# Two transformer blocks on one core: register loads, row weights and scatter waits in the expert stage

**Profiler page.** How to read it: one execution, slowest core, us unless ns; L and a number is a source line. 1 busy time by engine, 2 the same in 40 slices (tenths; PEclk the granted TensorE clock), 3 DMA queues, 4 the chain that set the end, 5 groups by cost and what they waited for, 6 DMA issues and landing times. The chain is left out here.

```text
span 1696.5 us, 31922 instructions
## 1 busy us (share of the span) xinstructions
PE 1114.3 (66%) x9299; PEld 725.3 (43%) x9301; DVE 961.9 (57%) x2372; ACT 782.3 (46%) x1660; POOL 912.5 (54%) x971
## 2 busy tenths in 40 slices
PE   2788888888688887690181666242204888888886
PEld 1333433333233332680070444232203766766665
DVE  2888887887688874677632888553300222222222
ACT  1577776776577775012041667332202333333332
POOL 1466665555455642340063678567773555655555
PEclk7899999998899997555585888655556999999998
DMA  4433443333333341550053113022121333333333
GB/s 106 152 83 93 112 101 90 96 83 84 79 87 90 83 113 57 189 184 5 3 147 62 31 31 126 7 88 73 62 92 47 49 50 50 51 51 51 51 51 35
DMA packets 101239, 131.41 MB, mean 77 GB/s; under 512 B 23314, under 2 KB 72658, under 8 KB 97410
## 3 DMA queue, kind: packets, MB, share of 16 engines
q0 software_dynamic: 40608, 44.17, 15.6%
q1 hardware_dynamic: 52466, 72.66, 13.8%
q10 hardware_dynamic: 8032, 12.93, 2.1%
HBM read 65.82 MB, written 63.33 MB: 76 GB/s over the span
## 5 line engine op out<-in xcount | busy, mean ns | idle before, releaser
L551 DVE TENSOR_REDUCE mx<-psS 128x2 f32<-128x768 f32 (+3 forms) x384 | 387.6, 1041 | 118.3 <-PE psS L442 117.1
L622 ACT ACTIVATE probs<-psE 128x512 f32<-128x512 f32 (+2 forms) x768 | 351.7, 523 | 128.4 <-PE psE L456 124.9
L2077 POOL DMA_INDIRECT out<-ex_y,ex_xg x144 | 223.8, 1554 | 182.1 <-DVE ex_y L2059 160.1
L344 POOL TENSOR_SCALAR_AFFINE_SELECT probs<-probs 128x512 f32<-128x512 f32 x256 | 161.6, 641 | 250.1 <-ACT probs L622 250.0
L456 PE MATMUL psE<-qop,kop 63*128 63x512 bf16 (+3 forms) x1024 | 186.8, 309 | 51.4 <-ACT probs L622 28.5
L2059 DVE TENSOR_SCALAR ex_y<-ex_psY,ex_xg 128x128 f32<-128x128 f32 x144 | 44.1, 347 | 275.0 <-DMA out<-ex_y,ex_xg 204.9
L468 PE MATMUL psY<-probs,vaug 128*32 128x512 f32 (+3 forms) x2048 | 170.6, 452 | 10.3 <-POOL probs L344 10.3
L2009 PE MATMUL ex_psY<-ah_w3s,ex_h 128*128 (+1 forms) x864 | 117.6, 287 | 66.4 <-DVE ex_h L2065 66.3
L1723 POOL DMA_INDIRECT expert_tab<-gt_table_rows,gt_idx x128 | 123.9, 968 | 43.4 <-issue 37.2
L442 PE MATMUL psS<-kop,qop 61*128 61x128 bf16 (+3 forms) x1024 | 141.2, 307 | 0.0
L2009 PEld LDWEIGHTS ex_psY<-ah_w3s,ex_h 128*128 128x128 f32 (+1 forms) x864 | 104.1, 194 | 82.9 <-issue 82.9
(11 more groups left out here) (320 smaller groups left out, 2264.5 us busy)
## 6 DMA issues: line engine op xcount, KB each, us to landing
y_scr<-ysb SPq DMA_DIRECT2D x64, 256.0 KB, 2.7
qkv_scr<-parts SPq DMA_DIRECT2D x32, 384.0 KB, 2.6
ex_xg<-expert_tab SPq DMA_DIRECT2D x72, 137.0 KB, 2.1
qop<-qkv_scr POOLq DMA_DIRECT2D x30, 192.0 KB
kop<-qkv_scr POOLq DMA_DIRECT2D x30, 192.0 KB
pj_num<-y_scr SPq DMA_DIRECT2D x16, 256.0 KB
pj_rec<-rec_scr SPq DMA_DIRECT2D x16, 256.0 KB
x_scr<-x_all ACTq DMA_DIRECT2D x16, 256.0 KB, 3.6
```

Of the source, the lines that this page charges most:

```text
L344: pool.affine_select(diag, diag, [[0, HG], [1, P]], ALU.is_ge, 0.0, base=0, channel_multiplier=-1).then_inc(s_msk, 1)
L551: dve.tensor_reduce(out, src, AX, ALU.max).then_inc(s_su, 1)
L622: act.activation(probs[st % 2][j][:, 2 * p + h0:2 * p + h0 + nh, :].rearrange("p h q -> p (h q)"), ring_bank(st, k)[:, 0:nh * W[j]], ACT.E ...
L2077: pool.indirect_dma_start(out, bass.IndirectOffsetOnAxis(ap=at, axis=0), y[m][:, a], None, compute_op=ALU.add)\
```

**Old kernel.**

| | before |
|---|---|
| median of the runs | 1705.3 us (1705.12 to 1707.68, 3 runs) |
| the profiled execution | 1699.02 us |
| its span, first to last instruction | 1696.5 us |
| mean granted TensorE clock | 0.827 |
| busy: TensorE, VectorE, ScalarE, GpSimd | 1114.3, 961.9, 782.3, 912.5 us |
| the expert stage: first load of rows to the end | 1292.6 to 1696.5 us |
| scaling of y (line 2059): VectorE idle before it | 275.0 us |
| down projection (line 2009): TensorE idle before it | 66.4 us |

**Reference program.**

```python
y = _rmsnorm(_layernorm(x), rms_w)
vals, idx = jax.lax.top_k(y @ gate_w.T, 2)
w_full = (softmax(vals)[..., None] * one_hot(idx, 8)).sum(-2)
h = silu(einsum('bsd,end->bsen', y, W1)) * einsum('bsd,end->bsen', y, W2)
out = einsum('bsen,emn->bsem', h, W3)
return x + x_normed + einsum('bsem,bse->bsm', out, w_full)
```

**Patch.** The expert's register load on VectorE goes away: ScalarE, which already holds the expert's number in a register, copies the tile's two columns of weights into a small new buffer `wc` (one of three), and VectorE reads that at a fixed address. One of the two limits goes away too, since GpSimd now waits, for every tile from the third on, until the scatters two tiles back have landed. The limit that stays is loaded ahead of VectorE's wait for the down projection. VectorE gets a wait for `s_xT`, ScalarE one for `s_yc`. The tables `turns`, `limf` and `lim` lose half of their width, and one semaphore has another name.

```diff
@@ gate @@
-            link(dve.tensor_tensor(limf[:], firsts[:].unsqueeze(1).to_broadcast([P, 2, NPAIR]), turns[:], ALU.add))
+            link(dve.tensor_tensor(limf[:], firsts[:], turns[:], ALU.add))
...
@@ experts @@
+        wc = [sb(f"wc{i}", [P, 2]) for i in range(3)]
...
@@ ScalarE @@
-                    e = bass.ds(act.value_load(emap[0:1, bass.ds(s + 1, 1)], min_val=0, max_val=E - 1), 1)
-                    act.activation(ws[m][:], w12[:, e].rearrange("p e a f -> p (e a) f"), ACT.Copy).then_inc(s_w, 1)
+                    e = act.value_load(emap[0:1, bass.ds(s + 1, 1)], min_val=0, max_val=E - 1)
+                    act.activation(ws[m][:], w12[:, bass.ds(e, 1)].rearrange("p e a f -> p (e a) f"), ACT.Copy).then_inc(s_w, 1)
...
                     act.wait_ge(s_x, s + 2)
+                    wait(act, s_yc, s - 1)
+                    act.activation(wc[(k + 1) % 3][:], xg[(k + 1) % NBUF][:, :, bass.ds(e + C, 1)].rearrange("p a o -> p (a o)"), ACT.Copy)
                     act.activation(xT[m][:], psX[:, m], ACT.Copy).then_inc(s_xT, 1)
@@ VectorE @@
+                    if not isinstance(s, int) or s > 1:
+
+                        landed = dve.value_load(lim[0:1, bass.ds(s - 1, 1)], min_val=32, max_val=32 * NPAIR)
                     wait(dve, s_y, s)
-                    e = bass.ds(dve.value_load(emap[0:1, bass.ds(s - 1, 1)], min_val=0, max_val=E - 1) + C, 1)
+                    dve.wait_ge(s_xT, s)
                     wait(dve, s_sc[v], scattered(s - 1, k - 1))
                     if not isinstance(s, int) or s > 1:
-
-                        landed = [dve.value_load(lim[0:1, bass.ds(NPAIR * back + s - 1, 1)], min_val=32, max_val=32 * NPAIR)
-                                  for back in ((0, 1) if not isinstance(s, int) or s > 2 else (0,))]
-                        for back, value in enumerate(landed):
-                            dve.wait_ge(s_sc[(v - 1 - back) % 3], value)
+                        dve.wait_ge(s_sc[(v - 1) % 3], landed)
                     for a in range(2):
-                        i = dve.tensor_scalar(y[v][:, a], psY[:, m, a], xg[(k - 1) % NBUF][:, a, e], None, ALU.mult)
+                        i = dve.tensor_scalar(y[v][:, a], psY[:, m, a], wc[v][:, a:a + 1], None, ALU.mult)
                     i.then_inc(s_yc, 1)
@@ GpSimd @@
                 pool.wait_ge(s_yc, t + 1)
-                if t >= 3:
-                    pool.wait_ge(s_sc[m], 32 * (t // 3))
+                if t >= 2:
+                    pool.wait_ge(s_sc[(t - 2) % 3], 32 * ((t - 2) // 3) + 32)
@@ constants @@
-        c_turns=wide(32.0 * ((np.arange(NPAIR)[None] - np.arange(1, 3)[:, None]) // 3), (P, 2, NPAIR), np.float32))
+        c_turns=wide(32.0 * ((np.arange(NPAIR) - 1) // 3), (P, NPAIR), np.float32))
```

More of the change, by code:

```diff
@@ L1632, in ahead_loads @@
                   w3s=([P, len(FC), E, C], F32), tri=([P, P], BF16), ones=([P, P], BF16),
-                  iota=([P, P], F32), slotb=([P, GT, E], F32), ids=([P, nt], I32), pad=([P, 2, YP], F32), turns=([P, 2, NPAIR], F32))
+                  iota=([P, P], F32), slotb=([P, GT, E], F32), ids=([P, nt], I32), pad=([P, 2, YP], F32), turns=([P, NPAIR], F32))
     a = {name: ctx.enter_context(nc.sbuf_tensor("ah_" + name, shape, dt)) for name, (shape, dt) in shapes.items()}
@@ L1675, in gate @@
         ef, rel, e7, firsts, empty, rowf = (sb(n, [P, NPAIR]) for n in ("ef", "rel", "e7", "firsts", "empty", "rowf"))
-        limf = sb("limf", [P, 2, NPAIR])
+        limf = sb("limf", [P, NPAIR])
         psX = [ctx.enter_context(nc.psum_tensor(f"gt_psX{i}", [P, T], F32)) for i in range(2)]
@@ L1843, in _ @@
             dve.tensor_copy(rowb[:], rowf[:])
-            link(dve.tensor_copy(lim[:], limf[:].rearrange("p a n -> p (a n)")))
+            link(dve.tensor_copy(lim[:], limf[:]))
         @block.tensor
@@ L1928, in experts @@
         s_x, s_xT, s_u, s_g, s_r, s_su, s_h, s_y, s_yc, s_w = (sem(n) for n in (
-            "turned", "xT_ready", "up_ready", "gate_ready", "rest_ready", "silu", "h_ready", "down_ready", "y_ready", "weights_ready"))
+            "turned", "xT_ready", "up_ready", "gate_ready", "rest_ready", "silu", "h_ready", "down_ready", "y_ready", "matrices_ready"))
         s_ld = [sem(f"loaded{n}") for n in range(NBUF)]
@@ L2127, in two_blocks_kernel @@
             mixer(nc, x_all, x_scr, ident, win, wout, prm, rows, loads, nb)
-            emap, rowb, lim = (sb(ctx, n, [P, w * NPAIR], I32) for n, w in (("emap", 1), ("rowb", 1), ("lim", 2)))
+            emap, rowb, lim = (sb(ctx, n, [P, w * NPAIR], I32) for n, w in (("emap", 1), ("rowb", 1), ("lim", 1)))
             gate(nc, x_all, ident, ahead, emap, rowb, lim, expert_tab, out, nb)
```

**Effect.** Run time went down by 4.4%.

The changed kernel takes **1630.5 us** in the median of its runs (1627.8 to 1633.1, 4 runs); beside it, on the same chip, the kernel before took 1705.2 (1702.6 to 1707.7, 4 runs). The ratio is 0.9562, with a 95% interval of 0.954 to 0.9584, so 4.4% less where 4.2% was forecast. The profiled execution took 1633.1 us.

The account below looks back on a forecast made before the run. TensorE was to become the bound at 4.15 us a tile. Gains of 0.8, 0.5, 69.9 and 0.2, together 71.4 us, took 1699.0 to 1627.6; with 6.3 added the forecast was 1634 us, range 1625 to 1657.

Parts of the forecast that it names:

- The loads on VectorE: Three register loads between matmuls and y, 0.72 us each; removed or moved ahead, VectorE's chain is 2.98 us, under TensorE's 4.15.
- y 0.4 us behind the matmuls: VectorE's remaining waits between down projection and y cost between 0.2 and some 0.6 us; the middle, 0.4, was taken.
- Chained tiles at 6.1 us: Tiles waiting for the scatter just before them: y to y 6.1 us, one register operation less than 6.1 to 6.2.
- First tiles at 0.8 us each: First tiles of the seven later experts: waiting for the preceding scatter costs 0.8 us each beyond TensorE's slack, 5.6 in all.
- Tile 3 to 68: From y of tile 3 to y of tile 68: 275.1 us instead of 344.97, including 0.9 for lower clock; 69.9 gained.
- ScalarE's delay 0.3 us against 0.40 of cover: Copying row weights on ScalarE delays xT by 0.3 us, within 0.40 us of cover before the next U matmuls, losing nothing.
- The rival in which ScalarE sets the pace: Copy, waits and address on ScalarE take 0.65 us, outgrowing cover by 0.25 us a tile: 1650 us; chance 15%.
- ScalarE's wait for y: ScalarE's weight copy waits for y three tiles back, which frees its buffer; 1.5 us to spare was claimed.
- GpSimd's wait at nothing: GpSimd's wait for scatters two tiles back binds only from a landing of 6.4 us, so it was costed at nothing.
- the rival's formula: Slower rival: GpSimd's new wait costs (1.85 + landing) / 2 per tile; 1724 us at a landing of 9 us; chance 2%.
- Landings: Scatter landings 3.3 us in the median, 4.8 at most; a rival had them grow to 4.8, giving 1654 us; chance 4%.
- The 6.3 us that I added between profile and runs: The timed runs' median, 1705.3 us, was 6.3 above the profiled execution's 1699.0; this was added to 1627.6 for the forecast.

Follow-up runs that it names:

- the four counts of loads: Kernels with three, two, one or no register loads on VectorE behind its wait for the down projection: ordinary tiles 5.19, 4.35, 4.14 and 4.15 us.
- the eight copies: Kernel after, with ScalarE copying the row weights eight further times per tile into buffers nobody reads, ahead of xT: 1665.3 us, ratio 0.9745.

**Why the prediction held, and where its steps were off.**

- **The loads on VectorE: held.** The tile went from 5.13 us to TensorE's 4.15, and the four counts of loads show why. An exposed load is covered on ordinary tiles, as it said.
- **y 0.4 us behind the matmuls: too much.** On ordinary tiles it stands 0.04 to 0.28 us behind, about the lower end of the bound (0.2), at which all waits but the last are done ahead. TensorE bound, so nothing came of it but 0.2 us more on tile 0 (1.0 gained, 0.8 forecast).
- **Chained tiles at 6.1 us: too little.** The 13 stand 6.04 to 6.33 us apart. The register operation that I took off was not between landing and y: that stretch was 0.15 us before and is 0.13 now. y of tile 0 to tile 3 takes 18.64 us, 0.2 gained instead of 0.5, and the tail 18.39, nothing gained instead of 0.2.
- **First tiles at 0.8 us each: close.** Seven down projections start 4.66 to 5.02 us after the one before, 5.0 us in all over 4.15, where 5.6 stood in the sum. The sum left out that the next one then starts 4.25 us behind, not 4.15, as a down projection for which TensorE had stood still takes 1.60 us (the row at 1350.39) and not 1.50.
- **Tile 3 to 68: 274.0 us, 275.1 forecast.** Of this, 2.71 us for tile 4 (2.98 forecast), 265.6 for 64 tiles and 5.0 for first tiles make 273.3. The 0.7 us that are left are seven times that 0.10. The 0.9 for short stretches at the lower clock was not needed: the granted clock was 1.00 from 1331.7 to 1606.4 us.
- **ScalarE's delay 0.3 us against 0.40 of cover: the delay too large, the cover right.** Measured 0.20 and 0.43. The rival in which ScalarE sets the pace needs 0.65 of delay; the eight copies made that case and its price.
- **ScalarE's wait for y: only partly as told.** On ordinary tiles the copy never waits for y. After chained and first tiles the wait binds, four times; TensorE's waits for xT come to 1.7 us in the whole stage.
- **GpSimd's wait at nothing: right, with a wrong price.** It cost nothing, but the rival's formula lacked the 0.75 us after a landing. With it, and a landing of 3.2 us, the loop is 2.9 us a tile (5.80 / 2), 1.25 under TensorE.
- **Landings: no growth.** They take 3.2, 3.3 and 4.3 us (minimum, median, maximum) at a tile pace that is a fifth shorter, against the earlier trace rows. The rule of the Trainium skill, DMA: Bandwidth & Descriptors, section Latency and other measured facts, that memory latency rises from 0.2 to 2 us at high load, does not show at this load: the DMA engines were busy 0.48 of the stretch from 1340 to 1600 us, against 0.36 in the earlier trace rows.
- **The sum.** The stage gave 72.0 us, 71.4 were forecast. That the two lie so close is partly luck, as the misses cancel: tile 0 gave 0.2 more than forecast, tiles 1 to 3 0.3 less, tile 3 to 68 1.0 more, the tail 0.3 less. The forecast of 1634 lies 3.5 above the median. The 6.3 us that I added between profile and runs were no property of the kernel: of the kernel after the profiled execution lies 2.5 above the median, not below it. How late the stage begins varies by more than 6.3 us from one execution to the next and may be the reason; the runs without a trace don't show it. The medians differ by 74.7 us, 2.7 more than the stage; whether the smaller tables in `gate` have a part in that can't be told from this.

**What to carry to other kernels.**

Close the loop of one step in time order before believing the list of waits: a wait that is put down to a DMA can be an engine's own sequencer loading registers. A register load that needs no late value belongs ahead of the wait; its place, more than its number, sets its price, and one behind the wait still costs wherever the bounding engine has nothing in hand. When work is moved to another engine, measure the room there with copies that nobody reads: it also tells which bound comes next.

**What was not expected of the hardware.**

GpSimd took 0.75 us from the landing that released its wait to the start of its next scatter, against 0.24 to 0.27 us from the end of a y that released it. With the wait one tile back the first tile of an expert then stood 13.8 to 18.3 us behind the y ahead of it, as VectorE, up to three tiles ahead, had to wait for GpSimd's whole backlog of 5.9 us a tile:

```profile
1396.64 0.61 DVE L2061 TENSOR_SCALAR ex_y<-ex_psY,ex_wc 128x128 f32<-128x128 f32 x2 [3.29 <-DMA out<-ex_y,ex_xg]
1414.47 0.61 DVE L2061 TENSOR_SCALAR ex_y<-ex_psY,ex_wc 128x128 f32<-128x128 f32 x2 [16.23 <-DMA out<-ex_y,ex_xg]
```
